# Gate product to VectorE, D times x to ScalarE, and a shorter norm chain in a joined Mamba-2 and FFN kernel

## The chip, the cores and the metric

One Trainium2 chip, one core. The time is device microseconds of that core. The kernel before has a median of 924.18 us over 3 runs (923.16 to 927.2).

## The reference

The input is u, 2048 x 512. Two pre-norm blocks with residuals follow each other: `x = x + mixer(layernorm(x))`, then `x = x + ffn(layernorm(x))`. The mixer is a Mamba-2 block with 16 heads of 64, a state of 64 and chunks of 64 rows. What matters here of it:

```
zxbcdt = u @ W_in.T                     # z (gate), x|B|C, dt
xBC = silu(conv_b + conv4(xBC)); dt = softplus(dt + dt_bias)
y = chunked_scan(x, dt, A, B, C)        # Y_diag + Y_off
y = y + x * D
y = y * silu(z)
y = y * rsqrt(mean(y * y) + 1e-5) * norm_w
out = y @ W_out.T
```

The FFN multiplies by 4-bit weights with group scales (1408 inner), has SiLU times up, a down product, and divides by the root mean square of the row.

## The kernel before, in words

The program is written by hand: each engine has its own instruction stream, and semaphores order them. The order of the calls in the source is the order in each queue. The mixer handles T = 256 rows per step, eight steps: a hardware loop of three rounds with two steps each, then two steps written out. Step s is pipelined with the projections of block s + 1 and the layer norm of block s + 2. The last step has no projections; between its parts stand the `head` pieces of the FFN (its layer norm, its unpacking of weights). Then the FFN runs in four blocks of 512 rows.

Within a step, on each engine:

- **TensorE** (`tensor`, `step`): for chunks 1 to 3 the scan product (`scan_y`, L398, into bank pY), the next state (`next_state`, L406, into pS) and between them the projection tiles of the next block (`tile`, L327 to L329, 12 matmuls each, into the two banks pA, freed by ScalarE). Then the square sums (`square_sums`, L414, into pM), a wait for dt, B and G (`wait_dt_b_g`), one tile, the dt/B/G transposes and products (`dt_b_g`, L357 to L364), the transposes of x for the first pair of chunks (`x_pair`, L387, into pX), the matmul that spreads the reciprocal roots over all partitions (`rsqrt_rows`, L423, into pM), three more tiles, the exponents (`exponents`, L378, into pE), and the output product in four quarters, with chunk 0 of the next block between them.
- **VectorE** (`vector`, `step`): the convolutions (`convs`, L843, three operations per tile), the dt chain (`dt_parts`, L860 to L873), `mix` (decay times C, L900), `decayed` (states, L908), `add_skip` (scan result plus D times x, L915), layer norm statistics, then the mean square L952, the Newton chain `rsqrt` (L814 to L820, each link waits for the one before), the diagonal matrices (L957), copies of dt/B/G, `x_dt` (x times dt, L891), normalising of y (L967), and the low half of y's fp16 split for row tile 0 (L971).
- **ScalarE** (`scalar`, `step`): it evacuates the projections (`conv_in` L538 and L540, `gate_in` L566), applies SiLU (`silu`, L551), squares y (`squares`, L586), makes the high fp16 half of y (L623), and the exponentials of the decays (`decays`, L574, with a table load before the first).
- **GpSimd** (`gpsimd`, `step`): per chunk D times x in place (`skip`, L703), the gate product (`gated`, L711), the tree of sums of squares (`sum_squares`, L728, three operations), then the normalising of the next input (L720) and y's low half for row tile 1 (L747).

VectorE and GpSimd so alternate on each chunk of y: skip, add_skip, gated, then squares on ScalarE and sums on GpSimd, whose last one releases L414. The chain L414, L952, L957, L423, L967, L623, L971 and the output product closes the step.

## Time and profile before

| | |
|---|---|
| median of 3 runs | 924.18 us (923.16 to 927.2) |
| the profiled execution | 927.85 us, span 926.1 us |
| TensorE busy | 750.9 us (81%) |
| VectorE busy | 695.7 us (75%) |
| ScalarE busy | 489.8 us (53%) |
| GpSimd busy | 399.6 us (43%) |
| mean granted TensorE clock | 0.915 |
| start-up, before the first step | to about 82 us |
| mixer steps | to about 606 us |
| FFN body | about 606 to 926 us |

### The profile page before, as it was taken

How to read it: one execution, taken by the hardware profiler on the slowest of the kernel's cores; microseconds unless marked ns; L12 is line 12 of the kernel's file. 1: busy time of each engine (PE TensorE's matmuls, PEld its weight loads, DVE VectorE, ACT ScalarE, POOL GpSimd, SP SyncE). 2: the span in 40 equal slices, each digit the busy share in tenths (PEclk: the TensorE clock that was granted, in tenths of full speed). 3: DMA queues.
4: the chain of work that ended last, by engine and by line, in shares of the span. 5: the costliest groups of instructions: out<-in, count | busy, mean ns of one | idle time of the engine just before them, and what ended most of it. 6: DMA issues, size and time to landing. Idle time of an engine off the chain costs nothing.

```text
span 926.1 us, 14791 instructions
## 1 busy us (share of the span) xinstructions
PE 750.9 (81%) x4955; PEld 438.4 (47%) x4976; DVE 695.7 (75%) x1262; ACT 489.8 (53%) x911; POOL 399.6 (43%) x359
## 2 busy tenths in 40 slices
PE   0357779789689788889789795665679999999997
PEld 0246555565465565566566563321224444444443
DVE  5687697687686885976976978889988767875771
ACT  3664553644544644555546533145566666676651
POOL 6003254253252342442442525236776656566640
PEclk9978888979979989889889989698889999999999
DMA  9024010300300300201101115030000000010012
GB/s 337 34 34 101 3 24 1 93 2 1 95 1 1 93 1 25 71 1 59 35 1 47 25 47 185 0 114 0 0 1 1 1 1 1 1 46 1 1 47 91
DMA packets 16430, 37.59 MB, mean 41 GB/s; under 512 B 3617, under 2 KB 3809, under 8 KB 15329
## 3 DMA queue, kind: packets, MB, share of 16 engines
q1 hardware_dynamic: 16352, 36.59, 13.3%
q8 instruction: 45, 0.74, 0.4%
q14 instruction: 33, 0.26, 0.1%
HBM read 27.41 MB, written 9.18 MB: 40 GB/s over the span
## 4 chain that ended last, share of the span: by engine, by line
PE 59%; DVE 23%; issue 9%; ACT 7%; POOL 1%; DVEq 0%; ACTq 0%; DMA 0%; POOLq 0%
PE pA L327 7%; PE pA L328 7%; PE pA L329 7%; PE f_pQ L1267 7%; PE f_pQ L1268 7%; DVE acc L843 4%; PE f_pD L1280 4%; PE f_pD L1281 4%; PE f_pD L1279 3%; PE pS L406 3%; PE pY L398 2%; PE pE L378 2%; PE pX L387 2%; DVE late L900 1%; DVE late L908 1%
## 5 line engine op out<-in xcount | busy, mean ns | idle before, releaser
L327 PE MATMUL pA<-m_xt_h,early_w_in_h 128*128 128x259 f16 x576 | 172.4, 299 | 50.9 <-DVE early_w_in_l L1021 22.7
L328 PE MATMUL pA<-m_xt_l,early_w_in_h 128*128 128x259 f16 x576 | 170.6, 296 | 0.0
L329 PE MATMUL pA<-m_xt_h,early_w_in_l 128*128 128x259 f16 x576 | 170.1, 295 | 0.0
L1386 POOL TENSOR_TENSOR f_parts_a<-f_parts_a,f_parts_b 128x512 f32<-128x512 f32 x88 | 114.6, 1302 | 115.2 <-DVE f_parts_b L1453 115.2
L843 DVE SCALAR_TENSOR_TENSOR acc<-raw,conv_w,acc 128x256 f32<-128x256 f32 x216 | 114.3, 566 | 15.6 <-ACT raw L540 12.3
L327 PEld LDWEIGHTS pA<-m_xt_h,early_w_in_h 128*128 128x128 f16 x576 | 60.5, 105 | 90.7 <-issue 45.7
L1453 DVE SCALAR_TENSOR_TENSOR f_parts_a<-f_pQ,early_gsc,f_parts_a 128x512 f32<-128x512 f32 x88 | 65.7, 747 | 47.0 <-ACT f_parts_a L1313 40.0
L1313 ACT ACTIVATE f_parts_a<-f_pQ,early_gsc 128x512 f32<-128x512 f32 x88 | 60.4, 686 | 73.4 <-PE f_pQ L1268 72.7
L1267 PE MATMUL f_pQ<-early_w_in_l,early_word 128*128 128x512 f16 x176 | 70.6, 401 | 30.3 <-DVE f_parts_b L1453 14.6
L728 POOL TENSOR_TENSOR late<-late 128x256 f32<-128x256 f32 (+2 forms) x96 | 60.0, 625 | 55.5 <-ACT late L586 49.6
L711 POOL TENSOR_TENSOR early_reused<-early_reused 128x512 f32<-128x512 f32 x16 | 29.8, 1861 | 95.1 <-issue 66.4
L1268 PE MATMUL f_pQ<-early_w_in_l,early_word 128*128 128x512 f16 x176 | 70.2, 399 | 0.0
L1267 PE MATMUL f_pQ<-xt_h,early_word 128*128 128x512 f16 x176 | 67.7, 385 | 1.4 <-DVE f_parts_b L1453 1.4
L1453 DVE SCALAR_TENSOR_TENSOR f_parts_b<-f_pQ,early_gsc,f_parts_b 128x512 f32<-128x512 f32 x88 | 65.2, 741 | 4.1 <-ACT f_parts_b L1313 3.6
L328 PEld LDWEIGHTS pA<-m_xt_l,early_w_in_h 128*128 128x128 f16 x576 | 61.1, 106 | 15.0 <-issue 4.4
L1268 PE MATMUL f_pQ<-xt_l,early_word 128*128 128x512 f16 x176 | 67.8, 385 | 0.0
L329 PEld LDWEIGHTS pA<-m_xt_h,early_w_in_l 128*128 128x128 f16 x576 | 60.6, 105 | 13.1
L711 POOL TENSOR_TENSOR late<-late 128x512 f32<-128x512 f32 x16 | 29.7, 1858 | 82.1 <-issue 53.9
L574 ACT ACTIVATE decay<-pE 128x512 f32<-128x512 f32 x64 | 34.7, 595 | 54.2 <-PE pE L378 54.1
L406 PE MATMUL pS<-late,bI 128*64 128x512 f32 x128 | 39.0, 691 | 29.7 <-DVE late L908 29.7
L1313 ACT ACTIVATE f_parts_b<-f_pQ,early_gsc 128x512 f32<-128x512 f32 x88 | 59.7, 679 | 3.4 <-PE f_pQ L1268 3.3
L1281 PE MATMUL f_pD<-wd_l,h_h 128*128 128x512 bf16 x154 | 58.4, 379 | 0.2
(212 smaller groups left out, 1727.9 us busy)
## 6 DMA issues: line engine op xcount, KB each, us to landing
late<-in_w_in SPq DMA_DIRECT2D x4, 1152.0 KB, 13.8
early_reused<-in_u SPq DMA_DIRECT2D x8, 512.0 KB, 4.8
seg_r<-seg_scratch SPq DMA_DIRECT2D x16, 256.0 KB, 5.2
late<-in_u SPq DMA_DIRECT2D x8, 512.0 KB, 4.1
x_scratch<-late SPq DMA_DIRECT2D x8, 512.0 KB, 2.8
out<-f_o SPq DMA_DIRECT2D x3, 1024.0 KB, 4.3
decay<-in_w_out SPq DMA_DIRECT2D x1, 2048.0 KB, 7.8
early_w_in_h<-x_scratch SPq DMA_DIRECT2D x2, 1024.0 KB, 6.3
```

The lines of the kernel that those rows point to most:

```text
L327: nc.tensor.matmul(out, a_h, b_h, start=start, stop=False)
L328: nc.tensor.matmul(out, a_h, b_l, start=False, stop=False)
L329: return nc.tensor.matmul(out, a_l, b_h, start=False, stop=stop)
L406: nc.tensor.matmul(pS[e * HALF:(e + 1) * HALF, :], bI[:, par, c, :], xsd.rearrange("p h q -> p (h q)")[:, e * 512:(e + 1) * 512], start=Tr ...
L728: pool.tensor_tensor(q[:, 0:m], q[:, 0:m], q[:, m:2 * m], ALU.add).then_inc(s_sum, 1)
L843: ins = dve.scalar_tensor_tensor(acc[:, i % ACCS, :], raw[:, i % RING, k:k + T], conv_w[:, m, k:k + 1], acc[:, i % ACCS, :], ALU.mult, ALU ...
L1267: nc.tensor.matmul(pQ[f % QB][:, :], w, xt_h[i % 2][:, k, :], start=True, stop=False)
L1268: nc.tensor.matmul(pQ[f % QB][:, :], w, xt_l[i % 2][:, k, :], start=False, stop=True).then_inc(s_fill, 1)
L1281: ins = nc.tensor.matmul(out[:, :], h_h[i % 2][:, g, ts], wd_l[:, g, :], start=False, stop=g == GT - 1)
L1313: act.activation((part_a, part_b)[n][:, gu, G % 2, :], pQ[f % QB][:, :], ACT.Copy, scale=gsc[:, g, gu, 2 * n:2 * n + 1]).then_inc(s_eva, 1)
L1386: pool.tensor_tensor(a, a, part_b[:, gu, G % 2, :], ALU.add).then_inc(s_c, 1)
L1453: dve.scalar_tensor_tensor(p, pQ[f % QB][:, :], gsc[:, g, gu, 2 * n + 1:2 * n + 2], p, ALU.mult, ALU.add).then_inc(s_evd, 1)
```

## The change

The gate product goes from GpSimd to VectorE, directly behind the next chunk's mix. D times x goes from GpSimd to ScalarE: for a pair of chunks eight activations of 128x128 with d_skip as the scale, behind the decays of chunk 0 and ahead of those of chunk 3. The Newton chain has three rounds instead of four, in the mixer's norm and in the FFN's (NLINK 10, NNEWTON 12). Normalising, high half and low half of y go in halves of four feature tiles each. The spread reciprocal roots go to the state's bank pS instead of pM. On TensorE the tile stands ahead of the wait for dt/B/G, and the transposes of x ahead of the dt/B/G transposes; on VectorE the first x times dt stands behind the low halves of row tile 0.

```diff
-NLINK = 13
+NLINK = 10
...
-        def rsqrt_rows(s, proj):
-
-            if proj:
-                pe.wait_ge(s_gc, 1 + (s + 2) * 3)
-            pe.wait_ge(s_ms, 1 + s + 1)
+        def rsqrt_rows(s):
+
+            pe.wait_ge(s_state, 1 + (s + 1) * 2 * NC)
             pe.wait_ge(s_diag, 1 + s * NT + NT)
-            last = nc.tensor.matmul(pM[:, 0:T], ones[:], diag[:].rearrange("p t n -> p (t n)"), start=True, stop=True)
+            last = nc.tensor.matmul(pS[:, 0:T], ones[:], diag[:].rearrange("p t n -> p (t n)"), start=True, stop=True)
...
             if proj:
+                tile(s + 1, IN_TAIL[2])
                 wait_dt_b_g(s + 1)
-                tile(s + 1, IN_TAIL[2])
+                x_pair(s + 1, 1 - par, 0, 0)
                 dt_b_g(s + 1, 1 - par)
-                x_pair(s + 1, 1 - par, 0, 0)
-            rsqrt_rows(s, proj)
+            rsqrt_rows(s)
...
+        def skip(s, par, pair):
+            ps = slice(pair * P, (pair + 1) * P)
+            act.wait_ge(s_xp, 1 + s * NC + 2 * pair + 2)
+            for j in range(JT):
+                last = act.activation(xT[par][:, j, ps], xT[par][:, j, ps], ACT.Copy, scale=d_skip[:, j:j + 1])
+            last.then_inc(s_xd, 1)
+
+        def y_hi(s, par, t):
+            for half in range(2):
+                js = slice(half * JT // 2, (half + 1) * JT // 2)
+                act.wait_ge(s_yn, 1 + 2 * s * NT + 2 * t + half + 1)
+                act.activation(y_h[t][:, js, :], xT[par][:, js, t * P:(t + 1) * P], ACT.Copy).then_inc(s_yh, 1)
...
+            y_hi(s, par, 0)
+            if proj:
                 gate_in(s + 1, other, IN_TAIL[3] - NCONV)
...
+            y_hi(s, par, 1)
+            if proj:
+                gate_in(s + 1, other, IN_TAIL[4] - NCONV)
+                gate_in(s + 1, other, IN_TAIL[5] - NCONV)
             if proj:
                 decays(s + 1, 0)
+                skip(s + 1, other, 0)
                 decays(s + 1, 1)
...
             if proj:
+                skip(s + 1, other, 1)
                 decays(s + 1, 3)
...
             for c in range(NC):
-                if c == 0:
-                    skip(s, par, 0)
-                gated(s, par, c)
-                if c + 1 < NC:
-                    skip(s, par, c + 1)
-                if c > 0:
-                    sum_squares(s, c - 1)
-            sum_squares(s, NC - 1)
+                sum_squares(s, c)
...
-            for i in range(4):
+            for i in range(3):
...
+        def gated(s, par, c):
+            cs = slice(c * CHUNK, (c + 1) * CHUNK)
+            dve.wait_ge(s_ya, 1 + s * NC + c + 1)
+            dve.wait_ge(s_free, 1 + (s + 1) * NPROJ)
+            dve.tensor_tensor(xT[par][:, :, cs], xT[par][:, :, cs], gate[par][:, :, cs], ALU.mult).then_inc(s_y, 1)
...
                 if c < NC - 1:
                     mix(s, par, c + 1)
+                gated(s, par, c)
...
-                x_dt(s + 1, 1 - par, 0, 0)
...
+            y_norm(par, 0)
+            for half in range(2):
+                js = slice(half * JT // 2, (half + 1) * JT // 2)
+                dve.wait_ge(s_yh, 1 + 2 * s * NT + half + 1)
+                dve.tensor_tensor(y_l[0][:, js, :], xT[par][:, js, 0:P], y_h[0][:, js, :],
+                                  ALU.subtract).then_inc(s_yl[0], 1)
+            if proj:
+                x_dt(s + 1, 1 - par, 0, 0)
+            y_norm(par, 1)
...
-NNEWTON = 15
+NNEWTON = 12
```

The order on TensorE behind the square sums (L414), in the loop's first step. Before (the twelve L327 to L329 rows are cut to the last three):

```order
L329 MATMUL pA<-m_xt_h,early_w_in_l 128x259
L357 MATMUL pM<-early_ident,dts 128x64 x2
L360 MATMUL pY<-early_ident,gc 64x64 x4
L364 MATMUL pY<-gc,bT 64x64 x4
L384 ISA
L385 ISA
L387 MATMUL pX<-early_ident,late 128x128 x4
L420 ISA
L422 REGISTER_ALU
L423 MATMUL pM<-diag,ones 128x256
```

and with the change:

```order
L368 REGISTER_ALU
L369 ISA
L370 ISA
L384 ISA
L385 ISA
L387 MATMUL pX<-early_ident,late 128x128 x4
L357 MATMUL pM<-early_ident,dts 128x64 x2
L360 MATMUL pY<-early_ident,gc 64x64 x4
L364 MATMUL pY<-gc,bT 64x64 x4
L420 REGISTER_ALU
L421 MATMUL pS<-diag,ones 128x256
```

The wait for dt/B/G (L368 to L370) now stands behind the tile, and the transposes of x (L387) ahead of the dt/B/G group. The ISA and REGISTER_ALU rows are waits and their counts.

The order on VectorE behind the diagonal matrices, in the same step. Before:

```order
L957 TENSOR_SCALAR diag<-early_ident,rs 128x128 x2
L879 COPY dtT<-pM 128x32
L881 COPY gc<-pY 64x256
L882 COPY bI<-pY 64x256
L891 TENSOR_TENSOR xs<-pX,dtT 64x512 x2
L967 TENSOR_TENSOR early_reused<-early_reused,pM 128x8x128 x2
L971 TENSOR_TENSOR late<-early_reused,late 128x1024
L891 TENSOR_TENSOR xs<-pX,dtT 64x512 x2
L900 TENSOR_TENSOR late<-decay,gc 128x1024
```

and with the change:

```order
L971 TENSOR_SCALAR diag<-early_ident,rs 128x128 x2
L878 COPY dtT<-pM 128x32
L880 COPY gc<-pY 64x256
L881 COPY bI<-pY 64x256
L927 TENSOR_TENSOR early_reused<-early_reused,pS 128x4x128 x2
L982 TENSOR_TENSOR late<-early_reused,late 128x512
L982 TENSOR_TENSOR late<-early_reused,late 128x512
L890 TENSOR_TENSOR xs<-pX,dtT 64x512 x2
L927 TENSOR_TENSOR early_reused<-early_reused,pS 128x4x128 x2
L890 TENSOR_TENSOR xs<-pX,dtT 64x512 x2
L899 TENSOR_TENSOR late<-decay,gc 128x1024
```

The two low halves and the first x times dt now stand between the normalising of row tile 0 and that of row tile 1.

## Rows read from the trace of the kernel before

**Rows 1.** Windows: stretch, its length, busy us (instructions) of PE, PEld, DVE, ACT, POOL, clock, DMA

```profile
286.64:351.61 64.97, 56.03 (x460) 38.05 (x461) 50.35 (x93) 34.04 (x68) 26.10 (x24) 0.92 0.13 34
606.00:686.00 80.00, 50.82 (x192) 18.00 (x192) 71.55 (x103) 45.83 (x77) 50.30 (x38) 0.88 0.10 33
```

**Rows 2.** Waits of TensorE from 275.0 to 340.2: us in total, times, longest

```profile
PE pS L406 <- DVE late L908: 4.2, 1, 4.2
```

**Rows 3.** Timeline of TensorE: start us, us, engine, line, operation, shapes, count [idle before <-releaser]

```profile
333.65 0.60 PE L414 MATMUL pM<-ones,late 128*128 128x1 f32 x4 [1.34 <-POOL late L728]
335.50 0.28 PE L327 MATMUL pA<-m_xt_h,early_w_in_h 128*128 128x259 f16 x1 [1.24 <-DVE var L952]
...
340.72 1.22 PE L423 MATMUL pM<-diag,ones 128*128 128x256 f32 x2
...
351.61 1.15 PE L398 MATMUL pY<-late,xs 128*64 128x64 f32 x32 [0.46 <-DVE late L900]
```

**Rows 4.** Durations by line over the whole span: ns min/median/max, first and last start

```profile
L860 DVE SCALAR_TENSOR_TENSOR dts<-dts x8: 411/1487/1489, 57.7 to 505.4; 64x256 f32<-64x256 f32 x8
L843 DVE SCALAR_TENSOR_TENSOR acc<-raw,conv_w,acc x216: 468/479/1560, 44.7 to 531.3; 128x256 f32<-128x256 f32 x108
```

**Rows 5.** Timeline of VectorE, dt chain and convolutions

```profile
307.44 1.49 DVE L860 SCALAR_TENSOR_TENSOR dts<-dts 64x256 f32<-64x256 f32 x1
308.97 1.16 DVE L862 TENSOR_TENSOR dts<-dts 64x256 f32<-64x256 f32 x1
...
314.20 2.46 DVE L843 SCALAR_TENSOR_TENSOR acc<-raw,conv_w,acc 128x256 f32<-128x256 f32 x6
...
319.45 4.25 DVE L843 SCALAR_TENSOR_TENSOR acc<-raw,conv_w,acc 128x256 f32<-128x256 f32 x6
...
326.86 1.31 DVE L843 SCALAR_TENSOR_TENSOR acc<-raw,conv_w,acc 128x256 f32<-128x256 f32 x1 [1.02 <-ACT raw L540]
```

**Rows 6.** Timeline of GpSimd, gate product of chunk 1 and first sums

```profile
306.53 2.12 POOL L711 TENSOR_TENSOR late<-late 128x512 f32<-128x512 f32 x1 [13.35 <-issue]
...
312.28 1.74 POOL L728 TENSOR_TENSOR late<-late 128x256 f32<-128x256 f32 x3 [2.42 <-ACT late L586]
```

**Rows 7.** Timeline of VectorE, norm chain and normalising

```profile
335.11 0.15 DVE L952 TENSOR_SCALAR var<-pM 128x2 f32<-128x2 f32 x1
...
338.31 0.54 DVE L957 TENSOR_SCALAR diag<-early_ident,rs 128x128 f32<-128x128 f32 x2
...
342.48 2.35 DVE L967 TENSOR_TENSOR late<-late,pM 128x1024 f32<-128x1024 f32 x2
```

**Rows 8.** Groups by form from 82 to 605: busy us, mean ns | idle before

```profile
L728 POOL TENSOR_TENSOR late<-late 128x256 f32<-128x256 f32 x32 | 30.9, 966 | 50.5 <-ACT late L586 49.6
...
L566 ACT ACTIVATE late<-pA,unscale 128x256 f32<-128x256 f32 x32 | 15.2, 473 | 45.0 <-PE pA L329 44.9
...
L586 ACT ACTIVATE late<-late 128x512 f32<-128x512 f32 x16 | 10.0, 627 | 4.3 <-POOL late L711 4.2
```

**Rows 9.** Timeline of ScalarE, last SiLU, table load, decays of chunk 1

```profile
338.32 0.41 ACT L551 ACTIVATE early_reused<-acc 128x256 f32<-128x256 f32 x1
...
347.84 1.28 ACT L574 ACT_TABLE_LOAD   x1
...
353.23 1.08 ACT L574 ACTIVATE decay<-pE 128x512 f32<-128x512 f32 x2 [3.01 <-PE pE L378]
```

**Rows 10.** Windows of the granted clock (the number behind the busy times)

```profile
317.80:322.40 4.60, 4.55 (x21) 2.70 (x22) 4.60 (x5) 1.86 (x5) 3.23 (x2) 0.63 0.52 61
...
336.20:343.00 6.80, 6.80 (x35) 4.79 (x34) 5.01 (x19) 0.78 (x2) 4.34 (x3) 0.52 0.01 4
```

**Rows 11.** Timeline of the last step: VectorE and GpSimd

```profile
562.84 2.12 DVE L900 TENSOR_TENSOR late<-decay,gc 128x1024 f32<-128x1024 f32 x1
...
577.85 4.30 POOL L728 TENSOR_TENSOR late<-late 128x256 f32<-128x256 f32 x6
...
583.33 0.16 DVE L952 TENSOR_SCALAR var<-pM 128x2 f32<-128x2 f32 x1 [1.35 <-PE pM L414]
```

More of the change, by code:

```diff
@@ L597, in step @@
                 silu(s + 1, other, 0)
-                act.wait_ge(s_yl[0], 1 + s)
-                act.wait_ge(s_yl[1], 1 + s)
+                act.wait_ge(s_yl[0], 1 + 2 * s)
+                act.wait_ge(s_yl[1], 1 + 2 * s)
             for c in range(1, NC):
@@ L619, in step @@
                 silu(s + 1, other, IN_TAIL[0])
+            y_hi(s, par, 0)
+            if proj:
                 gate_in(s + 1, other, IN_TAIL[3] - NCONV)
-            for t in range(NT):
-                act.wait_ge(s_yn, 1 + s * NT + t + 1)
-                act.activation(y_h[t], xT[par][:, :, t * P:(t + 1) * P], ACT.Copy).then_inc(s_yh, 1)
-                if proj:
-                    gate_in(s + 1, other, JT - 2 + t)
+            y_hi(s, par, 1)
+            if proj:
+                gate_in(s + 1, other, IN_TAIL[4] - NCONV)
+                gate_in(s + 1, other, IN_TAIL[5] - NCONV)
             if proj:
                 decays(s + 1, 0)
+                skip(s + 1, other, 0)
                 decays(s + 1, 1)
@@ L689, in scalar @@
         act.wait_ge(s_olo, JT)
+        act.wait_ge(s_rest, 48)
         decays(0, 0, first=True)
+        skip(0, 0, 0)
         decays(0, 1, first=True)
@@ L695, in scalar @@
         decays(0, 2, first=True)
+        skip(0, 0, 1)
         decays(0, 3, first=True)
@@ L744, in step @@
                 normalise(s + 2)
-            pool.wait_ge(s_yh, 1 + s * NT + 2)
-            pool.tensor_tensor(y_l[1], xT[par][:, :, P:2 * P], y_h[1], ALU.subtract).then_inc(s_yl[1], 1)
+            for half in range(2):
+                js = slice(half * JT // 2, (half + 1) * JT // 2)
+                pool.wait_ge(s_yh, 1 + 2 * s * NT + 2 + half + 1)
+                pool.tensor_tensor(y_l[1][:, js, :], xT[par][:, js, P:2 * P], y_h[1][:, js, :],
+                                   ALU.subtract).then_inc(s_yl[1], 1)
         used = [0]
@@ L820, in rsqrt @@
                 ins = dve.scalar_tensor_tensor(rs[:], b, 1.5, rs[:], ALU.add, ALU.mult)
-                if i < 3:
+                if i < 2:
                     link(ins)
@@ L913, in add_skip, with y_norm @@
             dve.wait_ge(s_yp, 1 + s * NC + c + 1)
-            dve.wait_ge(s_xd, 1 + s * NC + c + 1)
+            dve.wait_ge(s_xd, 1 + s * (NC // 2) + c // 2 + 1)
             dve.tensor_tensor(xT[par][:, :, cs], pY[:, :].rearrange("p (j l) -> p j l", j=JT), xT[par][:, :, cs],
                               ALU.add).then_inc(s_ya, 1)
+        def gated(s, par, c):
[3 more added lines that the diff above has]
+            dve.tensor_tensor(xT[par][:, :, cs], xT[par][:, :, cs], gate[par][:, :, cs], ALU.mult).then_inc(s_y, 1)
+        def y_norm(par, t):
+            ts = slice(t * P, (t + 1) * P)
+            for half in range(2):
+                js = slice(half * JT // 2, (half + 1) * JT // 2)
+                dve.tensor_tensor(xT[par][:, js, ts], xT[par][:, js, ts],
+                                  pS[:, None, ts].to_broadcast([P, JT // 2, P]),
+                                  ALU.mult).then_inc(s_yn, 1)
         def x1_tile(s, t):
@@ L964, in step @@
             dve.wait_ge(s_rb, 1 + s + 1)
-            for t in range(NT):
-                ts = slice(t * P, (t + 1) * P)
-                dve.tensor_tensor(xT[par][:, :, ts], xT[par][:, :, ts], pM[:, None, ts].to_broadcast([P, JT, P]),
-                                  ALU.mult).then_inc(s_yn, 1)
-            dve.wait_ge(s_yh, 1 + s * NT + 1)
-            dve.tensor_tensor(y_l[0], xT[par][:, :, 0:P], y_h[0], ALU.subtract).then_inc(s_yl[0], 1)
+            y_norm(par, 0)
+            for half in range(2):
+                js = slice(half * JT // 2, (half + 1) * JT // 2)
+                dve.wait_ge(s_yh, 1 + 2 * s * NT + half + 1)
[4 more added lines that the diff above has]
+            y_norm(par, 1)
             if proj:
@@ L999, in second @@
             mix(s, par, 1)
+            gated(s, par, 0)
         wlinks = [0]
```

16 lines of the change are left out of this document (2 added, 14 removed).

## The prediction, as it was put on record

> **What bounds the kernel now.** I read the windows first, then the waits, then the timelines of one step. The step from the start of one chunk-0 scan product (286.64) to the next (351.61) lasts 64.97 us, with TensorE busy for 56.03 and VectorE for 50.35 [rows 1], so neither share decides alone. The bound alternates. TensorE's own work leads from the scan product to about 302. Three waits of TensorE then show where others lead: 4.2 us for the decayed states of chunk 2 [rows 2], 1.3 for GpSimd's sums of squares, and 1.2 for VectorE's mean square, L952 [rows 3].
>
> Between those waits VectorE hardly pauses, and part of its time isn't work. Its L860, two SBUF inputs of 64x256, takes 1487 ns where the shortest of its kind takes 411; L843 (the convolution) takes 1560 at most and 479 at the median [rows 4]. In this step L860 and L862 take 1.49 and 1.16 us, just while GpSimd runs the gate product from 306.53 on and D times x behind it [rows 5, 6]. L862 has L860's shape, so I take its clean time as 0.42. Six convolutions from 319.45 on take 4.25 us where six from 314.20 on take 2.46, and one at 326.86 takes 1.31 [rows 5]; chunks 2 and 3 have their gate products there. So GpSimd's elementwise work holds VectorE's at just these places.
>
> **The change, part by part.** First stretch, up to the decayed states of chunk 2: gone with GpSimd's two operations are 1.49 - 0.42 and 1.16 - 0.42, together 1.8 us. Added is one gate product. Its price isn't in the trace on VectorE; half of L967 (1024 elements, a pair in 2.35 us, so 1.18 each [rows 7]) gives about 0.62 with its start-up. Without a hold the bound is 0.6; held by a first sum of squares (966 ns [rows 8]) it is 1.6. I take 0.62, because GpSimd is idle there. Net -1.2.
>
> Second stretch, from there to L952 at 335.11: 4.25 - 2.46 = 1.8 us of holds go at 319.45, and two gate products (1.24) come. The 0.6 gained is hidden, because VectorE waits 1.02 us at 326.86 for ScalarE anyway [rows 5]. Behind that wait the hold of 1.31 - 0.48 = 0.8 goes. So L952 comes 2.0 us earlier in all, and the square sums, whose releases run through ScalarE's queue, about 1.7 (an estimate, with VectorE's 2.0 as its other end).
>
> The norm chain: three Newton links go of the 14 between L952 at 335.11 and L957 at 338.31, 0.2 us each [rows 7], 0.6 in all. They lie beside TensorE's work, so they count only in the last step. On TensorE, the wait of 1.2 us for L952 (0.9 in every other step) now stands behind a projection tile and is covered. But the transposes of x move ahead of the dt/B/G transposes, and they need the last SiLU, which ScalarE runs only after it has evacuated that same tile (from 338.32 to 338.73 [rows 9]): some 0.4 for each, and the handoffs, so 1.0 us of new idle time, with the dt/B/G work and the row matmul queued behind it. Before, 1.9 us of transposes hid it. From 335.50 to the end of L423 (340.72 + 1.22 [rows 3]) the sequence is 6.4 us long, most of it at half clock: granted 0.52 from 336.2 to 343.0 [rows 10]. After: the square sums' matmuls, which end at 334.25 [rows 3], end at 332.55, and the sequence 6.4 + 1.0 + 0.1 later, at 340.05 instead of 341.94. VectorE has dropped the 1.4 us of x times dt that stood ahead of L967, so the normalising starts at 340.2 instead of 342.48 [rows 7]: -2.3.
>
> The tail in halves. Before, the table load starts at 347.84 [rows 9], 5.4 us after L967, and the scan product at 351.61 [rows 3], 9.1 after. After: two halves 1.3; the first lo waits for ScalarE's first hi (0.63 for 512 elements [rows 8]), both lo done at 2.75; x times dt 1.4, so 4.15; two halves to 5.4; the last hi to 6.1; then two gate evacuations, which stood between the hi copies before, so 6.95 instead of 5.4. The tail is 1.5 us longer and swallows most of the gain: -2.3 + 1.5 = -0.8 in this step, -0.4 where the wait for L952 was 0.9. Mean -0.6, and seven such steps: **-4.2 us**.
>
> D times x on ScalarE, eight operations per pair of chunks. No row shows 128x128 with a scale. From 512 elements at 627 ns and 256 with a scale at 473 [rows 8] it is at least 0.3; taking off what 128 elements cost at the slope between those two gives 0.4, less an overlap of 0.1 between starts: 2.5 us for eight. At most each costs the 0.63 of the 512 form, 5.0 us. ScalarE idles 3.01 us before the decays of chunk 1 [rows 9], and behind chunk 3's decays it waits for TensorE again. I take 2.5, the value nearest to the 256 row, and so a price of zero, with that idle time as cover. GpSimd's y_lo in halves stays ahead of its readers: zero.
>
> Last step (no projection): the mix at 562.84 takes 2.12 us [rows 11] where half as long is the rule, and the decayed states after it lose a like hold: 1.7 in all. GpSimd's sums, queued behind its gate product of chunk 3, end at 582.15, and L952 follows at 583.33 [rows 11]. After, the 1.7 of holds go, some 1.5 of holds in the FFN's first norm and 0.6 of its links; 1.9 of products come; and the sums no longer wait for a gate product on GpSimd, so that VectorE and TensorE's head transposes set the end, near 579.7. That is -3.6, and 0.6 for the second norm chain: **-4.2**, between -2 and -6.
>
> FFN: only its first block is led by VectorE (71.55 busy of 80.00 us [rows 1]); three links go there, -0.6. Prologue: a hold of 1 us and 0.6 of links against one product and waits that hide part: -0.5. Together **-1.1**.
>
> Clock: the idle time of 4.2 us was followed by 4.6 us at a granted 0.63 [rows 10], about 2 us lost. With 3.0 us of idle time one such spell of seven should be missed: **-2.2**, between 0 and -15.
>
> Sum: -4.2 - 4.2 - 1.1 - 2.2 = -11.7. The profiled execution took 927.85 us, 3.7 above the median of 924.18. 927.85 - 11.7 = 916.15, and against the median 912.5.
>
> **The rivals.** *The products are held (slower).* The moved product has two SBUF inputs, like L860, and GpSimd keeps the sums of squares. If each of the three products in VectorE-led stretches is held by a first sum, a step costs 2.9 us more: 7 x 2.9 = 20, so 933. It turns the sign from 1.7 us per step. Against it: the first sum starts at 312.28 [rows 6], 5 us after the product's place. For it: the sums of chunks 1 to 3 lie close to the products.
> The Trainium skill has a rule that speaks against this change: "SBUF — State Buffer", section "Who interferes with whom", says that a VectorE instruction with two SBUF inputs and a GpSimd instruction that reads SBUF exclude each other, the later one waiting for the whole of the earlier. By that rule the moved product stays exposed, and the time lies between 912.5 and 933. The rows of L860 agree with it.
>
> *The clock stays up.* Without the wait for L952 the 6.4 us sequence runs at full clock. It then ends where the diag matrices are ready, 5 us earlier; the longer tail takes back 1.5, and GpSimd's normalising of x, which would then overlap the lo halves, 1. A step gains 2.5: 17.5 + 4.2 + 1.1 = 23, so 901. Against it: around the square sums TensorE is still short of work, and 1 us of idle time is new.
>
> *A wash.* The tail grows by 0.8 more (lo halves held, or the first half starting late), so the steps give back 5.6 and the clock nothing: 912.5 + 5.6 + 2.2 = 920.
>
> *ScalarE too slow.* At 0.63 per operation the second group ends 2 us late and pushes the first evacuations, +1.2 per step: 912.5 + 8.4 = 921.
>
> **Chances.** Forecast 0.56, clock 0.15, wash 0.12, ScalarE 0.06, held 0.11. The forecast alone spans 906 to 918; 900 to 923 takes in the wash and ScalarE and leaves out most of the held case and part of the clock case. About 0.5% (4.6 us) is what a measurement of this kernel can tell from no change. Faster by more than that: 0.56 + 0.15 and part of the wash, 0.79. Within it: the rest, 0.11. Slower: 0.10.
>
> **What would show it.** L860 at 0.42 in every step; convolutions near 0.48 around chunks 2 and 3; TensorE's wait for the decayed states near 3.0 instead of 4.2; no wait for L952, but about 1 us ahead of the transposes of x; 10.6 us from the first normalising half to the scan product. A gate product on VectorE well over 0.7 us, TensorE's wait staying above 4, or ScalarE without a pause before the decays of chunk 1 would make the forecast wrong.

## The result, and the profile after

The changed kernel takes 895.27 us (median of 4 runs, 894.58 to 896.88) against 923.73 before: ratio 0.9687, 95% interval 0.9659 to 0.9714. The forecast was 912.5 with a range of 900 to 923: the sign was right, the gain more than twice as large (28.5 us where 11.7 were forecast), and the time lies outside the range. The profiled execution took 895.19 us, its span is 893.4.

The stages below are read from the timelines: first chunk-0 scan product (L398), mean square (L952, now L966), first normalising (L967, now L927). Mean of six whole steps, us:

| | scan to mean square | to normalising | to next scan | step |
|---|---|---|---|---|
| before | 49.45 | 7.05 | 9.45 | 65.95 |
| after | 47.37 | 4.33 | 10.46 | 62.15 |
| difference | -2.08 | -2.72 | +1.01 | -3.80 |

Windows of the kernel after (the columns of [rows 1]); the first is the step that answers to 286.64:351.61, the second runs from the first chunk-0 scan product to the last mean square:

```profile
271.03:332.63 61.60, 52.88 (x461) 35.66 (x461) 48.27 (x97) 38.71 (x88) 13.17 (x17) 0.97 0.13 36
147.38:550.53 403.15, 339.68 (x2970) 227.54 (x2970) 316.36 (x621) 248.63 (x550) 85.61 (x111) 0.97 0.16 45
316.70:322.15 5.45, 4.50 (x40) 3.58 (x41) 4.41 (x20) 0.78 (x2) 1.79 (x2) 1.00 0.02 5
301.14:304.10 2.96, 2.96 (x9) 1.03 (x10) 2.96 (x5) 0.93 (x2) 0.00 (x0) 0.50 0.10 11
```

The same stretch, and that around the norm, of the kernel before:

```profile
152.86:583.33 430.47, 363.87 (x2970) 242.36 (x2970) 329.79 (x596) 217.58 (x430) 168.27 (x160) 0.90 0.15 42
333.65:342.48 8.83, 7.58 (x40) 5.47 (x41) 6.57 (x25) 0.78 (x2) 4.13 (x3) 0.63 0.01 3
```

Read the second row of the one against the first of the other. TensorE runs the same 2970 instructions in 24.2 us less busy time: the change took no matmul away, it took away half clock (granted 0.90 before, 0.97 after). Around the norm the same 40 instructions were busy for 7.58 us at 0.63 and are for 4.50 at 1.00.

Timeline of TensorE after, the places of [rows 2, 3]:

```profile
301.14 1.98 PE L406 MATMUL pS<-late,bI 128*64 128x512 f32 x4 [3.13 <-DVE late L907]
...
316.70 0.60 PE L414 MATMUL pM<-ones,late 128*128 128x1 f32 x4 [1.31 <-POOL late L731]
...
319.60 0.65 PE L387 MATMUL pX<-early_ident,early_reused 128*128 128x128 f32 x4 [0.95 <-ACT early_reused L549]
...
320.67 0.68 PE L364 MATMUL pY<-gc,bT 64*64 64x64 f32 x8
...
321.28 0.70 PE L421 MATMUL pS<-diag,ones 128*128 128x256 f32 x2
...
332.63 1.15 PE L398 MATMUL pY<-late,xs 128*64 128x64 f32 x32 [0.36 <-DVE late L899]
```

The wait for the decayed states is 3.13 us (4.2 before), that for the mean square is gone, the one for the last SiLU is there (0.95). Timeline of VectorE after, the places of [rows 5, 7]:

```profile
291.85 0.68 DVE L921 TENSOR_TENSOR late<-late 128x512 f32<-128x512 f32 x1
292.45 0.41 DVE L859 SCALAR_TENSOR_TENSOR dts<-dts 64x256 f32<-64x256 f32 x1
292.89 0.42 DVE L861 TENSOR_TENSOR dts<-dts 64x256 f32<-64x256 f32 x1
...
296.87 3.08 DVE L842 SCALAR_TENSOR_TENSOR acc<-raw,conv_w,acc 128x256 f32<-128x256 f32 x6
...
303.35 2.45 DVE L842 SCALAR_TENSOR_TENSOR acc<-raw,conv_w,acc 128x256 f32<-128x256 f32 x6
...
312.38 2.17 DVE L842 SCALAR_TENSOR_TENSOR acc<-raw,conv_w,acc 128x256 f32<-128x256 f32 x3 [0.38 <-ACT raw L538]
...
317.96 0.15 DVE L966 TENSOR_SCALAR var<-pM 128x2 f32<-128x2 f32 x1
...
321.82 0.41 DVE L881 COPY bI<-pY 64x256 f32<-64x256 f32 x1
322.15 1.27 DVE L927 TENSOR_TENSOR late<-late,pS 128x512 f32<-128x512 f32 x2
```

The dt chain and the moved gate product (L921, 0.68) run unheld. Some convolutions are still held, now by GpSimd's sums of squares: six take 3.08 us at 296.87 (2.46 before) and three take 2.17 at 312.38, where three of them unheld take about 1.5. The sum beside the first group, from GpSimd's timeline after:

```profile
296.62 1.86 POOL L731 TENSOR_TENSOR late<-late 128x256 f32<-128x256 f32 x3 [28.35 <-ACT late L597]
```

The last copy out of the dt/B/G bank (321.82) now runs beside the row matmul (321.28). Before, it came ahead of it, and the x transposes ended at the same time; these two rows, one of TensorE and one of VectorE, stand just ahead of L423 at 340.72 [rows 3]:

```profile
339.71 1.11 PE L387 MATMUL pX<-early_ident,early_reused 128*128 128x128 f32 x4
...
340.26 0.41 DVE L882 COPY bI<-pY 64x256 f32<-64x256 f32 x1
```

### The profile page after: what moved, and what is told of

The parts are those of the page before. It is cut to its first block, busy times and chain, and to the rows that moved or that the text cites. A ratio compares the mean times of both kernels' runs of the same rounds, so it can differ in the third digit from the quotient of the medians.

```text
span 893.4 us, 14865 instructions
## 1 busy us (share of the span) xinstructions
PE 721.0 (81%) x4976; PEld 419.7 (47%) x4976; DVE 673.8 (75%) x1267; ACT 527.7 (59%) x1055; POOL 302.6 (34%) x303
## 4 chain that ended last, share of the span: by engine, by line
issue 37%; PE 33%; DVE 15%; POOL 9%; ACT 5%; POOLq 0%; DVEq 0%; DMA 0%; ACTq 0%
PE f_pQ L1283 7%; PE f_pQ L1284 6%; POOL late L731 5%; PE f_pD L1295 4%; PE f_pD L1296 4%; PE f_pD L1297 4%; POOL xn L723 3%; PE pA L327 1%; DVE wf L1461 1%; PE pA L329 1%; PE pA L328 1%; DVE acc L842 1%; DVE f_parts_b L1469 1%; POOL late L745 1%; DVE early_w_in_l L1442 1%
## 5 line engine op out<-in xcount | busy, mean ns | idle before, releaser
L327 PE MATMUL pA<-m_xt_h,early_w_in_h 128*128 128x259 f16 x576 | 164.3, 285 | 46.2 <-DVE early_w_in_l L1037 24.1
L731 POOL TENSOR_TENSOR late<-late 128x256 f32<-128x256 f32 (+2 forms) x96 | 56.5, 589 | 316.4 <-ACT late L597 310.3
L328 PE MATMUL pA<-m_xt_l,early_w_in_h 128*128 128x259 f16 x576 | 162.5, 282 | 0.0
L329 PE MATMUL pA<-m_xt_h,early_w_in_l 128*128 128x259 f16 x576 | 162.2, 282 | 0.0
L842 DVE SCALAR_TENSOR_TENSOR acc<-raw,conv_w,acc 128x256 f32<-128x256 f32 x216 | 105.0, 522 | 12.6 <-ACT raw L538 9.4
L327 PEld LDWEIGHTS pA<-m_xt_h,early_w_in_h 128*128 128x128 f16 x576 | 58.3, 101 | 82.9 <-issue 38.7
L329 PEld LDWEIGHTS pA<-m_xt_h,early_w_in_l 128*128 128x128 f16 x576 | 57.7, 100 | 10.3
L1295 PE MATMUL f_pD<-wd_h,h_h 128*128 128x512 bf16 x154 | 58.4, 379 | 0.8 <-issue 0.8
L1296 PE MATMUL f_pD<-wd_h,h_l 128*128 128x512 bf16 x154 | 58.4, 379 | 0.0
L1406 POOL TENSOR_TENSOR h_l<-f_h,h_h 128x512 f16<-128x512 f32 x44 | 56.4, 1283 | 2.2 <-ACT h_h L1338 2.0
L536 ACT ACTIVATE acc<-pA,conv_b,conv_w 128x256 f32<-128x256 f32 x72 | 40.2, 559 | 28.6 <-PE pA L329 28.2
```

The source lines that it names most:

```text
L327: nc.tensor.matmul(out, a_h, b_h, start=start, stop=False)
L328: nc.tensor.matmul(out, a_h, b_l, start=False, stop=False)
L329: return nc.tensor.matmul(out, a_l, b_h, start=False, stop=stop)
L731: pool.tensor_tensor(q[:, 0:m], q[:, 0:m], q[:, m:2 * m], ALU.add).then_inc(s_sum, 1)
L842: ins = dve.scalar_tensor_tensor(acc[:, i % ACCS, :], raw[:, i % RING, k:k + T], conv_w[:, m, k:k + 1], acc[:, i % ACCS, :], ALU.mult, ALU ...
L1295: nc.tensor.matmul(out[:, :], h_h[i % 2][:, g, ts], wd_h[:, g, :], start=g == 0, stop=False)
```

## The experiments

All are timed against the kernel before on their own chip. Chips differ by a few us, so ratios are compared: 0.001 is 0.9 us, and the changed kernel stands at 0.9687 (measured on another chip than the rest). Differences to it are given as ratios times 924 us. "Stages" are the first three columns of the table above, again as means of six steps.

### One part undone at a time

**TensorE's old order.**

```diff
-                tile(s + 1, IN_TAIL[2])
                 wait_dt_b_g(s + 1)
-                x_pair(s + 1, 1 - par, 0, 0)
+                tile(s + 1, IN_TAIL[2])
                 dt_b_g(s + 1, 1 - par)
+                x_pair(s + 1, 1 - par, 0, 0)
```

> The changed kernel with TensorE's old order around the norm: wait for the mean square, projection tile, dt/B/G transposes, x transposes, row matmul. The stretch from the mean square to the first normalising took 7.37 us before and 4.19 after, at a granted clock of about 0.5 and 1.0. Theory A (the order did it: the tile ahead of the wait fills the idle time, so TensorE's clock stays up): the wait of about 1 us and the half clock come back, 2 to 3 us per step, seven steps, so 909 to 916 us. Theory B (the work taken from GpSimd did it, by itself): 894 to 898 us, stretch still near 4.2 us.

Measured: 900.88 us, ratio 0.9743 (0.9698 to 0.9789), 5 us slower. Stages 46.57, 5.47, 10.48. The norm's stretch grows by 1.1 us, at a granted 0.74 in one step:

```profile
322.03:328.70 6.67, 5.62 (x38) 4.16 (x39) 4.53 (x20) 0.78 (x2) 3.00 (x3) 0.74 0.01 4
```

The time lies between both theories. But in this run the tile behind the square sums is at half clock again in all seven steps (its matmuls take 0.42 us instead of 0.27): with everything else changed, the order decides the clock at the norm. It is worth 5 of the 29 us, so it is a part and not the whole cause.

**Tile first, x transposes second.**

```diff
                 tile(s + 1, IN_TAIL[2])
                 wait_dt_b_g(s + 1)
-                x_pair(s + 1, 1 - par, 0, 0)
+                nc.tensor.matmul(pM[:, 256:257], ybuf[:, 0, 0, :], ones[:, 0:1], start=True, stop=True)
                 dt_b_g(s + 1, 1 - par)
+                x_pair(s + 1, 1 - par, 0, 0)
```

> The changed kernel with the projection tile still ahead of the wait, but the dt/B/G transposes ahead of the x transposes, as before (one more one-column matmul carries the wait). Theory A, tile alone: the wait for the last SiLU (0.95 us) is covered by the dt/B/G work, so 890 to 896 us. If the clock needs the x transposes first: 903 to 912. Theory B: 894 to 898.

Measured: 893.90 us, ratio 0.9653 (0.9612 to 0.9693), about 3 us faster than the change, though the intervals overlap; the median lies in theory A's range and just below theory B's. The norm's stretch is 3.71: what helps in the new order is the tile ahead of the wait; with the x transposes first, as in the change, a step is 0.6 us longer.

**The tile alone, in the kernel before.** 

```diff
-                wait_dt_b_g(s + 1)
                 tile(s + 1, IN_TAIL[2])
+                wait_dt_b_g(s + 1)
+                nc.tensor.matmul(pM[:, 256:257], ybuf[:, 0, 0, :], ones[:, 0:1], start=True, stop=True)
                 dt_b_g(s + 1, 1 - par)
```

> The kernel before, with one edit: the projection tile moved ahead of the wait for the mean square (a one-column matmul carries the wait). Theory A: the half clock goes here too, 2 to 3 us per step, so 904 to 912 us. Theory B: nothing, 921 to 925 us, since the mean square comes as late as before. Both needed together: 915 to 921.

Measured: 923.04 us, ratio 0.996 (0.9937 to 0.9982), in theory B's range. The norm's stretch falls to 5.90, but the next grows to 10.62, and a new wait stands among TensorE's (us in total, times, longest, 150 to 550 us):

```profile
PE pM L423 <- DVE bI L883: 9.4, 5, 2.2
```

So the tile alone does little: behind TensorE's order stands the wait for VectorE's copies. Nor does it bring the clock back here: some matmuls around the norm are at half clock in all seven steps.

**Four Newton rounds in the mixer.** 

```diff
-            for i in range(3):
+            for i in range(4):
```

with three more links counted.

> The changed kernel with four Newton rounds in the mixer's norm (the FFN keeps three). Theory A (TensorE sets the row matmul): the three links of 0.2 us are hidden in all steps but the last, 895 to 897 us. Theory C (at full clock the norm chain is what the row matmul waits for): 0.6 us in each of eight steps, 899 to 901 us.

Measured: 904.27 us, ratio 0.9767 (0.9727 to 0.9807), 7 us slower, more than either theory gave. Stages 47.85, 4.52, 10.61: only 0.2 us a step stand in the norm's stretch, 0.5 in the one ahead of it, which holds no Newton link; the granted clock over the steps is 0.95 instead of 0.97. Seven times 0.2 and 0.6 in the last step are 2 of the 7 us; theory C has the mechanism of those alone. The rest goes with the clock: from the first whole step to the last mean square TensorE's 2970 instructions are busy for 347.72 us in this run and for 339.68 in the change.

**Both products back on GpSimd**, with their code of before.

```diff
             for c in range(NC):
-                sum_squares(s, c)
+                if c == 0:
+                    skip(s, par, 0)
+                gated(s, par, c)
+                if c + 1 < NC:
+                    skip(s, par, c + 1)
+                if c > 0:
+                    sum_squares(s, c - 1)
+            sum_squares(s, NC - 1)
```

> The changed kernel with both products back on GpSimd (gate product and D times x as before); TensorE's new order, three Newton rounds, halves and the rows in the state's bank stay. Undoing the order alone cost 5.6 us of the 28.5, a fourth round 9. Theory B (the moved products bring most, by shortening the waits of TensorE): 912 to 920 us, about 7 to 12 us below the kernel before. Theory D (norm part and products each remove one of the two half-clock spells of a step, about 10 us each): 908 to 914.

Measured: 915.83 us, ratio 0.9898 (0.9835 to 0.9961): the median lies in theory B's range and 2 us above theory D's, which the interval doesn't exclude. Stages 49.56, 4.33, 10.46: the first is that of before, the norm's stretch is that of the change. One of its norms:

```profile
330.20:335.66 5.46, 4.51 (x40) 3.58 (x41) 4.27 (x20) 0.78 (x2) 1.69 (x2) 1.00 0.02 5
```

In this step TensorE waited 4.25 us for the decayed states, as long as before, and 1.45 for the sums, and the norm still runs at full clock. It does so in six of the seven steps.

**Only the products moved, in the kernel before.** The reverse of that diff on GpSimd, and the change's `gated` on VectorE and `skip` on ScalarE.

> The kernel before with only the two products moved (gate product to VectorE, D times x to ScalarE by pairs); old norm chain, order, whole tiles, rows in the transposes' bank. Theory B: 903 to 908 us, most of the gain, wait for the decayed states 3.1 instead of 4.2 us. Theory D: 911 to 915, with the half-clock spell behind the wait for the decayed states shorter or gone and the one at the norm (6.8 us from 335.9 on) still there.

Measured: 904.93 us, ratio 0.9761 (0.9712 to 0.9809), theory B's number. Stages 47.93, 6.82, 8.93: the first falls, the norm stays long, at a granted 0.56 in this step:

```profile
321.01:330.22 9.21, 7.96 (x40) 5.67 (x41) 6.54 (x26) 0.78 (x2) 4.39 (x3) 0.56 0.01 3
```

The products are worth 22 us, the norm part 9, together near the 29 of the whole. The two parts hardly overlap, and the first shows in the first column, the second in the second. The norm part's 9 us contain a loss: it also holds the tail in halves, which cost 13 us (two runs further down).

**Rows in the transposes' bank again.**

```diff
-            pe.wait_ge(s_state, 1 + (s + 1) * 2 * NC)
+            if proj:
+                pe.wait_ge(s_gc, 1 + (s + 2) * 3)
+            pe.wait_ge(s_ms, 1 + s + 1)
```

> The changed kernel with the row matmul written to the bank of the dt transposes again, so that it waits for VectorE's three copies (L878 to L881), which in the changed kernel run while the row matmul does. Wait added: the copies end at 322.15 and the row matmul started at 321.28, so 1 us and a handoff per step, seven steps: 902 to 905 us. If the clock falls again at the norm for it: 905 to 912.

Measured: 908.77 us, ratio 0.9809 (0.9768 to 0.985), 11 us slower. The wait is there in every step:

```profile
330.83 0.84 PE L423 MATMUL pM<-diag,ones 128*128 128x256 f32 x2 [0.94 <-DVE bI L883]
```

0.94 us, seven times, is 6.6 us. The rest of the 11 goes with the clock, the second case of the expectation: granted 0.94 over the steps, and TensorE's same 2970 instructions are busy for 353.04 us instead of 339.68.

**The tail in whole tiles**: normalising, hi and lo of y whole, one evacuation between the hi copies, as before. On VectorE:

```diff
                 dt_b_g(s + 1, 1 - par)
+                x_dt(s + 1, 1 - par, 0, 0)
...
             y_norm(par, 0)
-            for half in range(2):
...
-            if proj:
-                x_dt(s + 1, 1 - par, 0, 0)
             y_norm(par, 1)
+            dve.wait_ge(s_yh, 1 + s * NT + 1)
+            dve.tensor_tensor(y_l[0], xT[par][:, :, 0:P], y_h[0], ALU.subtract).then_inc(s_yl[0], 1)
```

> The changed kernel with the tail as before: normalising, hi and lo of y in whole tiles, x times dt ahead of the normalising, one gate evacuation between the hi copies. Normalising to scan product took 10.48 us in halves and 9.13 before. If my sum's term holds (halves cost 1.3 to 1.5 us a step) this gives 0 to -9 us net of the 1.4 us that x times dt puts ahead of the normalising: 886 to 895. If the halves earn their place (the later normalising moves everything): 896 to 900.

Measured: 885.19 us, ratio 0.9551 (0.9511 to 0.9591), 13 us faster than the change. Stages 47.26, 5.88, 7.76. The normalising comes 1.55 us later and the scan product 2.7 us earlier behind it. ScalarE's rows say where, first of the change, then of this run:

```profile
322.86 1.23 ACT L592 ACTIVATE late<-late 128x512 f16<-128x512 f32 x2 [3.39 <-DVE late L927]
...
326.89 1.23 ACT L592 ACTIVATE late<-late 128x512 f16<-128x512 f32 x2 [2.44 <-DVE late L927]
...
328.86 1.28 ACT L572 ACT_TABLE_LOAD   x1
```

```profile
322.72 1.06 ACT L590 ACTIVATE late<-late 128x1024 f16<-128x1024 f32 x1 [1.13 <-DVE late L921]
324.04 1.04 ACT L590 ACTIVATE late<-late 128x1024 f16<-128x1024 f32 x1
...
325.47 1.28 ACT L572 ACT_TABLE_LOAD   x1
```

In the change, lo of tile 0 and x times dt stand on VectorE between the two normalisings, ScalarE waits 2.44 us for the second, and the table load comes 6.0 us after the first hi copy instead of 2.75. The halves lose what they were cut for.

**The gate product alone back on GpSimd.**

```diff
             for c in range(NC):
-                sum_squares(s, c)
+                gated(s, par, c)
+                if c > 0:
+                    sum_squares(s, c - 1)
+            sum_squares(s, NC - 1)
```

> The changed kernel with the gate product alone back on GpSimd. Both products back cost about 19 us (915.8). Theory E (the gate product is what held VectorE: the dt chain's L860 and L862 at 1.49 and 1.16 us instead of 0.42): 908 to 914 us. If D times x did most of it: 897 to 902.

Measured: 906.66 us, ratio 0.9787 (0.9743 to 0.9831), 9 us slower, just below theory E's range. VectorE's groups of this run (busy us, mean ns | idle before):

```profile
L869 DVE SCALAR_TENSOR_TENSOR dts<-dts 64x256 f32<-64x256 f32 x6 | 8.9, 1487 | 0.0
L871 DVE TENSOR_TENSOR dts<-dts 64x256 f32<-64x256 f32 x6 | 2.5, 416 | 0.2
```

and of the run with both products back, where the first link takes 1488 ns as well:

```profile
L871 DVE TENSOR_TENSOR dts<-dts 64x256 f32<-64x256 f32 x6 | 7.0, 1162 | 0.2
```

The gate product holds the first link of the dt chain, D times x the second. The two holds of [rows 5] are told apart.

**D times x alone back on GpSimd**, in this order on its queue:

```diff
             for c in range(NC):
+                if c == 0:
+                    skip(s, par, 0)
+                if c + 1 < NC:
+                    skip(s, par, c + 1)
                 sum_squares(s, c)
```

> The changed kernel with D times x alone back on GpSimd, per chunk. Theory E: 896 to 902 us (ScalarE has idle time for it either way, and VectorE is held only at one place). If D times x did most of it: 906 to 914.

Measured: 923.94 us, ratio 0.9975 (0.9945 to 1.0005): slower than with both back, and beyond both theories. VectorE's and GpSimd's timelines:

```profile
388.54 0.69 DVE L914 TENSOR_TENSOR early_reused<-pY,early_reused 128x512 f32<-128x512 f32 x1 [2.86 <-POOL early_reused L718]
```

```profile
385.65 1.66 POOL L727 TENSOR_TENSOR late<-late 128x256 f32<-128x256 f32 x3 [7.63 <-ACT late L590]
387.39 1.04 POOL L718 TENSOR_TENSOR early_reused<-early_reused,d_skip 128x512 f32<-128x512 f32 x1
```

D times x of chunk 3, ready long before, stands behind a sum that waits for ScalarE's square, and VectorE waits for it. This run tells the price of my queue order, not of the operation.

**The same, with all four ahead of the sums.**

```diff
             for c in range(NC):
+                skip(s, par, c)
+            for c in range(NC):
                 sum_squares(s, c)
```

> The changed kernel with D times x on GpSimd, all four chunks ahead of the sums of squares. In the run with them between the sums, VectorE waited 2.86 us for the one of chunk 3. If that queue was the reason for its 924 us: 895 to 903 us here. If D times x on GpSimd itself holds VectorE (mix and decayed states of the tail): 908 to 918.

Measured: 904.07 us, ratio 0.9798 (0.9752 to 0.9844), 10 us slower than the change, just above the first theory's range. The queue made most of the loss of the run before, 16 us. What stays: normalising to scan product takes 11.04 instead of 10.46, 4 us over seven steps; the other 6 are not traced further.

### Bank and order together, and the clock by itself

**The bank alone, in the kernel before**: the edit of the run with the rows in the old bank, turned round:

```diff
-            if proj:
-                pe.wait_ge(s_gc, 1 + (s + 2) * 3)
-            pe.wait_ge(s_ms, 1 + s + 1)
+            pe.wait_ge(s_state, 1 + (s + 1) * 2 * NC)
```

> The kernel before with the row matmul in the state's bank, nothing else. Before, the row matmul starts at 340.72, when VectorE's three copies end (340.67) and also when the x transposes end (340.82 by their length). Theory G (two bounds at the same time, so one alone gives nothing): 922 to 926 us. If the bank alone frees it: 914 to 919.

Measured: 925.27 us, ratio 1.0012 (0.9989 to 1.0035): nothing.

**Bank and tile first, in the kernel before**: both diffs.

> The kernel before with bank and tile first. The tile alone gave 0.4% and a wait of up to 2.2 us for the copies. Theory G: both bounds go, 1 to 2 us per step and then the half clock with them: 905 to 915 us. If the clock at the norm stays down for another reason: 917 to 921.

Measured: 913.15 us, ratio 0.9884 (0.9845 to 0.9922). Stages 49.40, 5.85, 8.51. One part gives 0, the other 0.4%, both give 1.2%: theory G, though the clock over the steps comes back only to 0.94. Two things ended at the row matmul at the same time, and neither showed as a wait. The gain over the tile alone isn't in the norm's stretch (5.85 against 5.90, since x times dt still stands ahead of the normalising) but behind it, 8.51 against 10.62: the row matmul no longer waits 2 us for the copies, and takes 0.70 us or less in four of the seven steps where it took 1.22.

**The kernel before, with TensorE kept busy.**

```diff
+        def fill(n):
+            for _ in range(n):
+                nc.tensor.matmul(pM[:, 0:T], w["in_h"][:, 0, 0:P], xt_h[:, 0, 0:T], start=True, stop=True)
...
+            if proj:
+                fill(12)
             pe.wait_ge(s_sum, 1 + 3 * NC * (s + 1))
...
+                    if c == 2 and proj:
+                        pe.wait_ge(s_tl, 1 + (s + 2) * NT)
+                        fill(36)
                     next_state(s, par, c)
```

> The kernel before, with matmuls of no use in two of TensorE's waits of each step: 36 of 128x256 ahead of the wait for the decayed states of chunk 2 (4.0 us of 4.2) and 12 ahead of that for the sums of squares (1.3). The outputs don't change. Theory H (the clock is a large part): the two spells at half clock of 6.8 us in each step, 75 us in all, shrink by half or more, and 8 to 20 us go: 904 to 916 us. If the half clock lies where TensorE isn't the bound: 921 to 930.

Measured: 908.45 us, ratio 0.982 (0.9785 to 0.9854), 17 us faster by work that is thrown away. Stages 48.97, 5.84, 8.49, against 49.45, 7.05, 9.45 before. Windows of this run, the steps and one norm:

```profile
148.79:563.73 414.94, 365.44 (x3258) 254.45 (x3258) 335.77 (x596) 218.13 (x430) 164.20 (x160) 0.98 0.16 44
323.47:330.94 7.47, 5.21 (x45) 4.13 (x45) 6.45 (x26) 0.78 (x2) 2.69 (x3) 1.00 0.01 3
```

288 more matmuls, and TensorE's busy time grows by 1.6 us. The granted clock at the norm is 1.00 with the old order, the old bank, four rounds, the products on GpSimd and the wait of 1.32 us for the mean square still there. And the copies' wait comes out from behind the transposes:

```profile
329.52 0.70 PE L429 MATMUL pM<-diag,ones 128*128 128x256 f32 x2 [0.95 <-DVE bI L891]
```

So half clock alone cost the kernel before about 17 of its 924 us, 1.2 a step in the norm's stretch and 1.0 behind it. It goes when the waits ahead of the norm, for the decayed states and for the sums, are filled, though the wait for the mean square stays. Which of the two counted is not told apart: both were filled in one run.

### What beats the change

**Decayed states of chunk 2 early.**

```diff
-                if c > 1:
+                if c > 2:
                     decayed(s, c)
...
                     dt_parts(s + 1, 1 - par)
+                if c == 1:
+                    decayed(s, 2)
```

> The changed kernel with the decayed states of chunk 2 ahead of the six convolutions of chunk 1 on VectorE. TensorE waits 3.13 us for them in each of seven steps, and behind that wait its records show 3.4 us at half clock in five of the steps. Theory F (wait and half clock are both on the path): 3 us of wait less 1.2 us by which the convolutions come later, and up to 1.5 us of clock, so 876 to 886 us. If the path goes over the convolutions and ScalarE instead: 893 to 899.

Measured: 884.22 us, ratio 0.9538 (0.9507 to 0.9569), 14 us faster. TensorE's waits for the decayed states from 150 to 550 us, first of the change, then of this run:

```profile
PE pS L406 <- DVE late L907: 18.6, 8, 3.1
```

```profile
PE pS L406 <- DVE late L907: 6.6, 11, 0.6
```

The time is in theory F's range, near its upper end, but its mechanism is only half right. 12 us of this wait are gone, and 9.5 of them come back at another, for ScalarE's evacuation of the projection tiles, again the change first:

```profile
PE pA L327 <- ACT raw L538: 5.4, 6, 1.0
```

```profile
PE pA L327 <- ACT raw L538: 14.9, 13, 1.5
```

What remains is mostly clock: the six whole steps are 9.8 us shorter, and 6.6 of them are TensorE's busy time, 310.61 us instead of 317.20.

**The same in the kernel with whole tiles**: both diffs.

> The kernel with the tail in whole tiles (885 us) and the decayed states of chunk 2 early as well. Theory F: 866 to 877 us. If the path goes over the convolutions: 883 to 889.

Measured: 875.11 us, ratio 0.9447 (0.9417 to 0.9477); theory F's range was 866 to 877.

**The last SiLU ahead of the evacuation** on ScalarE, in that kernel.

```diff
-                gate_in(s + 1, other, IN_TAIL[2] - NCONV)
                 silu(s + 1, other, IN_TAIL[0])
+                gate_in(s + 1, other, IN_TAIL[2] - NCONV)
```

> The kernel with whole tiles and early decayed states (875 us), and on ScalarE the last SiLU ahead of the evacuation of the tile that stands before it. TensorE's wait of 0.95 us ahead of the x transposes goes. If that wait is on the path, as my sum had it: 0.4 to 0.9 us per step, 869 to 872 us. If the diag matrices set the row matmul (they end 0.2 to 0.5 us before it starts): 0 to 0.4 us per step, 872 to 875.

Measured: 870.91 us (6 runs), ratio 0.9421 (0.9397 to 0.9446), in the first case's range; the gain over the run before, 0.0026, is as large as its uncertainty. The norm's stretch goes from 5.89 to 5.28, so the wait of 0.95 us lay mostly on the path.

**x times dt behind the normalising**, and the last projection tile ahead of the x transposes, in the kernel of the run before.

```diff
-                x_dt(s + 1, 1 - par, 0, 0)
...
             y_norm(par, 1)
+            if proj:
+                x_dt(s + 1, 1 - par, 0, 0)
...
                 tile(s + 1, IN_TAIL[4])
-                x_pair(s + 1, 1 - par, 0, 1)
                 tile(s + 1, IN_TAIL[5])
+                x_pair(s + 1, 1 - par, 0, 1)
```

> The same, and x times dt behind the normalising instead of ahead of it on VectorE, with the last projection tile ahead of the x transposes that it then delays. The first hi copy starts 1.4 us earlier, the second one and with it the table load and the decays some 0.8 us: 0.4 to 0.8 us per step less than the run before, 864 to 870 us. If lo of the first tile is held or late instead, no change.

Measured: 869.09 us (6 runs), ratio 0.9401 (0.9378 to 0.9423). Stages 45.82, 3.85, 8.73, granted clock 1.00 over the steps. The last gain is within the uncertainty of both runs. This is the best version here, 3% below the change.

## Why the prediction was right and wrong

**First stretch, -1.2: right, in part by luck.** In the step shown, scan product to decayed states fell from 31.21 to 30.11. L859 takes 0.41 us, the product stayed unheld at 0.68 (0.62 forecast). Two effects that the sum didn't have cancel: the first sum of squares holds the convolutions (+0.6), and two later links of the dt chain, 0.70 and 0.62 us before, take 0.35 and 0.48.

**Mean square 2.0 us earlier: right.** 2.08 in the mean of six steps (1.54 in the one shown).

**The norm: the step that failed.** "The sequence is 6.4 us long, most of it at half clock ... After: ... the sequence 6.4 + 1.0 + 0.1 later." The new wait was sized rightly (0.95 for 1.0), the length of the sequence was not: it was kept at half clock. From the tile behind the square sums to the end of the row matmul it lasts 4.8 us with that wait in it (317.16 to 321.98), and not 7.5, and from mean square to normalising 2.72 us a step go where the sum had 0.3. Over seven norms the term is short by 17 us, most of the 21 by which 916.15 missed the 895.19 of the profiled execution. Two things make up the 2.72. The clock and the order are about 1.2 (1.1 come back with the old order, 1.2 go in the run with fill). The place of x times dt is 1.5 (5.88 with it ahead of the normalising in the whole-tile run, 4.33 without); the sum had 0.5 for it, since it let the row matmul end only that much before x times dt did. Both need the shorter sequence. I took the clock of a stretch as a property of that stretch. The run with fill and that with the old order show that it hangs on what TensorE does and waits for ahead of it. One more reason was in the rows and not in the sum: the bank, which I had among the words of the change and priced at nothing, frees the row matmul from L882, which ended 0.05 us before it began. In the kernel before it counts only together with the order.

**The rival "the clock stays up"** had the mechanism. It put the normalising 5 us earlier in the step, and 4.8 were measured (2.08 + 2.72). Its step of -2.5 is too small against the measured -3.80, because it lengthened the tail by 2.5 where 1.01 came: 901 where 895 came. It had 0.15 of the chance. Against it I held that 1 us of idle time was new; but 1.24 went at the same place. That the shorter wait for the decayed states (1.1 less) kept the clock up is not shown, and two runs speak against it: with both products back the wait is 4.25 us and the norm at full clock, with the old order it is 3.13 and the norm at half clock.

**The clock term, -2.2 "between 0 and -15"**, was sized at one place, the spell behind the decayed states. The bound of -15 was the right order (17 by the fill run), and with it the sum ends at 900, the end of the range; the time is 5 us below.

**The tail, +1.5: roughly right,** 1.01 in the mean of six steps and 1.35 in the one shown. That the halves are a loss, which the sum implied, the whole-tile run shows: -13 us.

**ScalarE's D times x at no cost: right.** Eight take 2.44 us (2.5 forecast), and 0.68 us of idle time is left ahead of the next decays (the third row):

```profile
330.16 1.08 ACT L572 ACTIVATE decay<-pE 128x512 f32<-128x512 f32 x2
331.13 2.44 ACT L585 ACTIVATE early_reused<-early_reused,d_skip 128x128 f32<-128x128 f32 x8
334.25 1.08 ACT L572 ACTIVATE decay<-pE 128x512 f32<-128x512 f32 x2 [0.68 <-PE pE L378]
```

**Last step -4.2:** -5.1 from its scan product to the normalising. **Prologue and first step:** the chunk-0 product behind them comes 5.5 us earlier (147.38 instead of 152.86), where about 1.1 was forecast; the norm of the first step had the half clock too. **From the last normalising on:** 337.95 us before, 338.64 after, so the FFN's share of the gain (0.6 forecast) isn't to be seen.

**The products are held: fell.** The Trainium skill's rule in "SBUF — State Buffer", "Who interferes with whom", holds in itself, and the runs with one and with both products back agree: 1487 ns and 1162 ns against 416. But the moved product meets a sum of squares seldom, and its mean is 0.69 to 0.73 us. A rule on contention needs both operations at one time, and the first sum starts at 296.62, 4 us behind the product. What the sums do hold is convolutions, some 0.6 us at each of two places in the step shown.

**The signs** that the prediction named came true nearly all (L859 at 0.41, a wait of 3.13 for the decayed states, 0.95 ahead of the transposes of x, 10.46 us from the normalising to the scan product), and the time was still outside the range. None of them tells the forecast from the rival with the clock; the granted clock at the norm would have.

**Not settled:** how the clock's gain is shared between the parts of the change, since the products, the order, the bank and the links each shorten idle time as well as work. Of the 7 us of the fourth round some 5 go with TensorE's clock, but why 0.6 us of links bring the half clock back in some steps stays open.

## What to carry to other kernels

Where a row shows TensorE at half clock, don't carry that clock over to the changed kernel: look at the waits and the order ahead of it in the same step, and test it with matmuls that are thrown away. One run says what the clock is worth. Where two things end together ahead of an instruction, removing one can give nothing (1.0012 here) and the profile shows no wait for either, so look at what ends within 0.1 us of its start before pricing a part at zero. A piece of work cut in halves must keep its second half from queueing behind other work of the same engine.

## What the runs showed of the hardware

The granted clock at the norm was 0.52 after waits of 4.2, 1.34 and 1.24 us, and 1.00 after fills, with one wait of 1.32 us left. It was also 1.00 after waits of 4.25 and 1.45 us in the run with both products back, whose tile stands directly behind the square sums, so the waits alone don't tell it. The Trainium skill, "TensorE: Matmul & The Clock Gate", "A second HAM failure mode: psum-queue depth-cycling", tells of a kernel that cycles through PSUM banks, in which short idle times between groups of matmuls make the clock fall and recover over and over. The trace agrees: before the change the tiles' matmuls take 0.27 us at full clock and 0.42 at half, with a spell of half clock around the norm in each of seven steps. Small delays went with more than themselves here: four rounds added 0.2 us to the norm's stretch and 0.8 to a step, the old bank 1.1 and 2.2.

GpSimd's hold on VectorE comes in lumps: a 64x256 operation with two SBUF inputs takes 0.42 us free, 1.49 where the gate product runs beside it and 1.16 where D times x does.
